# First norm of a two-layer transformer kernel: GpSimd normalizes, ScalarE evicts head pair 0's keys and queries

### What does this kernel compute?

```python
x = x + L0_attn(layernorm(x))     # c_q = x@W_dq, Q = c_q@W_uq; c_kv = x@W_dkv, K = c_kv@W_uk, V = c_kv@W_uv
                                  # 16 heads of 64, D_C = 256, causal softmax, out @ W_o
x = x + L0_moe(layernorm(x))      # 8 experts, gates under 0.1 dropped
x = x + L1_attn(layernorm(x))     # 16 heads, full softmax
x = x + L1_group_attn(layernorm(x))   # 64 of 128 groups of 16 rows; their output is added to those rows
```

### What does the change do?

VectorE's part of the stage is reduced to the statistics; GpSimd applies the norm. Keys and queries of head pair 0 are made inside the stage, block by block, in banks 4 and 5, and evicted by ScalarE; VectorE only squares them. GpSimd's memsets come before the norm, the accumulating transfers of the second sequence after it, and the load of `w_l0o` that waits for them goes in among the masks.

```diff
-            order = [("k", q) for q in range(4)] + [("q", q) for q in range(4)]
+            order = [(kind, q) for q in range(4) for kind in "kq"]
...
+    def pool_norm(self, po, s, g):
+        po.wait_ge(self.f_o32, s - 1, 1)
+        po.wait_ge(self.a_rs, s, g)
+        for t in (2 * g, 2 * g + 1):
+            po.wait_ge(self.a_tr, s, t - 4) if t >= 4 else None
+            po.go(po.e.tensor_scalar(
+                self.pl(P5 + (t % 4) * 1024, 1024), self.x(t),
+                self.mv[:, 2 * t:2 * t + 1], self.rs[:, t:t + 1],
+                ALU.subtract, ALU.mult)).then_inc(self.a_xn.sem)
...
         for i in plan.masked:
+            if s and i == plan.masked[32]:
+                po.wait_ge(self.d_acc, s - 1, GS - 1)
+                po.dma(self.pl(P2, 8192), self.d["w_l0o"], self.d_w0o)
...
             if s == 0:
+                self.pool_ones(po, 0)
+                self.pool_ones(po, 1)
                 po.wait_ge(self.d_x[0], s, 0)
                 po.dma(self.pl(P4, 4096), self.d["w_l0a"], self.d_w0a)
+                for g in range(5):
+                    self.pool_norm(po, s, g)
+                po.dma(self.pl(P1 + 8192, 6144), self.d["w_l0b"], self.d_w0b)
+                for g in range(5, 8):
+                    self.pool_norm(po, s, g)
+                po.wait_ge(self.d_w0b, s, 0)
+                po.dma(self.pl(P2, 8192), self.d["w_l0o"], self.d_w0o)
+            else:
+                po.wait_ge(self.f_v, s - 1, 1)
                 self.pool_ones(po, 0)
                 self.pool_ones(po, 1)
-                po.wait_ge(self.d_x[5], s, 0)
-                po.dma(self.pl(P1 + 8192, 6144), self.d["w_l0b"], self.d_w0b)
-                po.wait_ge(self.d_w0b, s, 0)
-            else:
+                for g in range(8):
+                    self.pool_norm(po, s, g)
                 self.pool_add_groups(po, s - 1)
-                self.pool_ones(po, 0)
-                self.pool_ones(po, 1)
-                po.wait_ge(self.d_acc, s - 1, GS - 1)
-            po.dma(self.pl(P2, 8192), self.d["w_l0o"], self.d_w0o)
             self.pool_masks(po, s)
...
+    KQ_AT = ({8: (0, 1), 10: (2, 3)}, {4: (0,), 6: (1,), 8: (2,), 10: (3,)})
     def pe_pre(self, pe, s):
...
+            for b in self.KQ_AT[min(s, 1)].get(k, ()):
+                pe.wait_ge(self.a_cev, s, 4 * b + 3)
+                for kind in "kq":
+                    self.pe_fill_whole(pe, s, 0, (kind, 0, b))
...
+    def fill_bank(self, L, g):
+        first = L == 0 and g[0] in "kq" and g[1] == 0
+        return (4 if first else 6) + self.plan[L].groups[g] % 2
...
     act_pre:
+            for b in self.KQ_AT[min(s, 1)].get(k, ()):
+                for kind in "kq":
+                    g = (kind, 0, b)
+                    ac.wait_ge(self.t_fl[0], s, self.plan[0].groups[g])
+                    ac.go(ac.e.activation(
+                        self.kq_at(0, g), self.bank(self.fill_bank(0, g)), AF.Copy,
+                        bias=0.0, scale=1.0 if kind == "k" else 0.125)
+                        ).then_inc(self.t_fe[0].sem)
...
     dve_pre:
             dv.wait_ge(self.d_x[g], s, 0)
+            dv.wait_ge(self.a_xn, s, 2 * g - 7) if g >= 4 else None
             self.dve_stats(dv, g, self.a_stat)
-            dv.wait_ge(self.a_rs, s, g)
-            for t in (2 * g, 2 * g + 1):
-                dv.wait_ge(self.f_o32, s - 1, 1)
-                dv.wait_ge(self.a_tr, s, t - 4) if t >= 4 else None
-                self.dve_apply(dv, t, self.pl(P5 + (t % 4) * 1024, 1024), 0,
-                               self.a_xn)
...
     dve_attention:
-            self.dve_fill(dv, s, L, [g])
+            if L == 0 and g[0] in "kq":
+                self.dve_norm_use(dv, s, L, g)
+            else:
+                self.dve_fill(dv, s, L, [g])
```

More of the change, by code:

```diff
@@ L1090, in fill_ready @@
             pe.wait_ge(self.d_w0b, s, 0)
-            pe.wait_ge(self.a_cev, s, 15)
+            pe.wait_ge(self.a_cev, s, 4 * m + 3 if kind in "kq" else 15)
         elif kind in "kq":
@@ L1133, in fill_banks_free @@
         elif L == 0:
-            pe.wait_ge(self.a_tev, s, 15)
+            pe.wait_ge(self.f_o32, s - 1, 1)
         else:
@@ L1168, in pe_fill_whole @@
         for h in range(2 if kind == "v" else 1):
-            out = self.bank(6 + f % 2, 256 if kind == "v" else 512, 256 * h)
+            out = self.bank(self.fill_bank(L, g), 256 if kind == "v" else 512, 256 * h)
             for c in range(m):
@@ L1268, in pe_attention @@
         for g in plan.init:
+            if L == 0 and g[0] in "kq":
+                continue
             if L == 1 and g == ("k", 0, 3):
```

### What does the profiler show before the change?

The page is one execution under the profiler, slowest core; times in us unless marked ns, Lnnn a source line. Parts: engine busy times, 40 slices in busy tenths (PEclk is TensorE's granted clock), DMA queues, the critical chain, the costliest instruction groups (busy, mean ns, idle before and its releaser), DMA issues.

```text
span 3248.4 us, 56620 instructions; the slowest of 8 cores (3229.7 to 3248.4 us)
## 1 busy us (share of the span) xinstructions
PE 3024.3 (93%) x23396; PEld 1378.3 (42%) x23396; DVE 1736.5 (53%) x3212; ACT 1950.0 (60%) x2371; POOL 186.8 (6%) x362
## 2 busy tenths in 40 slices
PE   5999899999989999999879998999999899999997
PEld 3333354444444444433433333544444444444333
DVE  6666685444643343335657667864446434333365
ACT  3999870000249999994249998600003599999921
POOL 0111100000000000000021211000000000000000
PEclk9999999999999999999989999999999999999999
DMA  7011224410001111132981111323100011111234
GB/s 167 25 31 31 47 38 72 73 27 1 1 10 30 33 28 33 31 57 71 243 160 30 32 31 44 60 54 65 27 1 1 19 25 34 27 33 31 57 75 136
DMA packets 82342, 161.48 MB, mean 50 GB/s; under 512 B 45570, under 2 KB 45698, under 8 KB 78244
## 3 DMA queue, kind: packets, MB, share of 16 engines
q0 software_dynamic: 12768, 86.58, 15.6%
q1 hardware_dynamic: 69316, 71.28, 7.5%
HBM read 208.73 MB, written 25.69 MB: 72 GB/s over the span
## 4 chain that ended last, share of the span: by engine, by line
PE 75%; ACT 10%; DVE 8%; DMA 3%; issue 3%; POOL 0%; SPq 0%; DVEq 0%; ACTq 0%
PE ps L1376 25%; PE ps L1257 17%; PE ps L1203 12%; PE ps L1224 8%; ACT pool L1692 6%; PE ps L1172 2%; PE ps L1466 2%; PE ps L1080 2%; DMA z<-pool 1%; ACT pool L1737 1%; DVE pool L2005 1%; PE ps L1055 1%; DVE pool L1862 1%; PE ps L1451 1%; DMA pool<-row_sums 1%
## 5 line engine op out<-in xcount | busy, mean ns | idle before, releaser
L1692 ACT ACTIVATE pool<-ps,negc 128x1024 bf16<-128x1024 f32 (+3 forms) x1664 | 1612.4, 1093 | 66.3 <-PE ps L1224 63.7
L1257 PE MATMUL ps<-pool 64*128 64x512 bf16 (+2 forms) x6656 | 996.4, 366 | 32.3 <-DVE pool L2005 13.3
L1376 PE MATMUL ps<-pool 128*128 128x512 bf16 x4096 | 900.2, 380 | 6.1 <-DVE xres L2155 6.1
L1203 PE MATMUL ps<-pool 64*128 64x512 bf16 (+1 forms) x5520 | 656.4, 332 | 12.1 <-DVE nrm L1953 4.6
L1224 PE MATMUL ps<-pool 64*128 64x512 bf16 (+3 forms) x3328 | 615.2, 367 | 32.6 <-ACT pool L1692 29.4
L1376 PEld LDWEIGHTS ps<-pool 128*128 128x128 bf16 x4096 | 395.3, 98 | 490.7 <-issue 15.8
L2155 DVE SCALAR_TENSOR_TENSOR xres<-ps,w,xres 128x512 f32<-128x512 f32 x512 | 379.1, 750 | 388.6 <-PE ps L1376 388.4
L1257 PEld LDWEIGHTS ps<-pool 64*128 64x128 bf16 x6656 | 309.9, 94 | 424.0 <-PE ps L1257 123.7
L1632 ACT ACTIVATE lnv<-mv,cst 128x2 f32<-128x2 f32 x48 | 14.4, 300 | 655.4 <-DVE mv L1858 655.4
L1203 PEld LDWEIGHTS ps<-pool 64*128 64x128 bf16 x5520 | 265.2, 94 | 256.3 <-PE ps L1203 20.5
L1224 PEld LDWEIGHTS ps<-pool 64*128 64x128 bf16 x3328 | 161.9, 94 | 271.8 <-ACT pool L1692 169.5
(11 more groups left out here) (181 smaller groups left out, 1831.3 us busy)
## 6 DMA issues: line engine op xcount, KB each, us to landing
pool<-row_sums SPq DMA_DIRECT2D x256, 128.0 KB, 2.9
pool<-w_exp POOLq DMA_DIRECT2D x16, 2048.0 KB, 15.4
xres<-x SPq DMA_DIRECT2D x16, 1024.0 KB, 16.9
out<-xres SPq DMA_DIRECT2D x16, 1024.0 KB, 9.0
pool<-w_l1qk POOLq DMA_DIRECT2D x16, 512.0 KB, 6.0
out<-pool POOLq DMA_DIRECT2D x16, 512.0 KB, 35.8
pool<-w_l0o POOLq DMA_DIRECT2D x2, 2048.0 KB, 15.8
z<-pool SPq DMA_DIRECT2D x256, 2.0 KB, 1.7
```

What stands on the lines that cost most here:

```text
L1203: ins = pe.go(pe.e.matmul(out, lhsT, rhs, start=j % (2 * m) == 0, stop=j % (2 * m) == 2 * m - 1, tile_position=(64 * half, 0)))
L1257: ins = pe.go(pe.e.matmul(self.bank(4 + h, w, c0), self.pl(self.vbuf(pair) + kt * VT + (hp % 2) * 192 + h * 64, 128, 64 * q, 64 * q + 64), ...
L1376: ins = pe.go(pe.e.matmul(self.bank(b), self.pl(P1 + c * 2048 + t * 128, 128), self.pl(self.EXPERT_AT[ex] + c * 1024 + nh * 512, 512), sta ...
L1692: ac.go(ac.e.activation(at[:, :, c0:512], src, AF.Exp, bias=self.negc[:, hp % 2:hp % 2 + 1], scale=1.0)).then_inc(self.t_ex[L].sem)
```

### How long did it take before?

| | |
|---|---|
| time, median of 3 | 3249.33 us |
| the profiled execution: its own time | 3249.97 us |
| its span on the slowest core (cores 3229.7 to 3248.4) | 3248.4 us |
| TensorE matmul busy | 3024.3 us (93%) |
| ScalarE busy | 1950.0 us (60%) |
| VectorE busy | 1736.5 us (53%) |
| GpSimd busy | 186.8 us (6%) |
| granted TensorE clock, mean by core | 0.981 to 0.985 |

### What did the forecast say?

TensorE was taken to bound the kernel and most of the changed stage. Terms 4.4 + 5.6 + 7.3 + 3 - 4 - 4 = 12.3, plus a little from the clock, gave 14 us off 3249.3: 3235 us, range 3220 to 3251.

### Did it help?

New time over old: 1.0171, so slower.

The changed kernel takes 3307.24 us (median of 4 runs, 3304.68 to 3308.53) against 3250.69: a ratio of 1.0171, 95% interval 1.0158 to 1.0183. It is 1.7% slower, some 56 us, where 14 us less were forecast.

What follows compares the result with a forecast made beforehand.

Steps and rivals of the forecast that it cites:

- GpSimd's time per tile: Both norm stages: GpSimd normalizes a 1024-element tile in 1.3 to 1.8 us, first tiles about 2 us later per sequence; 4 us lost.
- the late transfers: Second sequence: accumulating transfers start some 20 us later and reach into attention, costing 4 us.
- the serial evictions and squares: End of the norm stage: VectorE's evicting and squaring of head pair 0's keys and queries shortens, removing 6.4 and 7.6 us.
- keys and queries made earlier: Norm stage between its down-projections: these groups lengthen it by an estimated 2 us each time, leaving net 4.4 and 5.6.
- The stall of 7.3 us: Second sequence's norm: two VectorE applications took 8.96 us beside GpSimd's transfer issue and memsets, otherwise some 1.6; 7.3 us go.
- VectorE's freed time: Second sequence's norm: VectorE, freed for statistics, starts the first product perhaps 3 us earlier.
- strongest way to a slower kernel: GpSimd takes 3 us a tile, outlasting a block's products, and late accumulation stalls the first contexts: 3262 us.

### Why was the prediction wrong?

The kernel got 1.7% slower (3307.2 against 3250.7 us) because GpSimd takes 3.8 us to normalize a tile, and because the accumulating transfers behind its norm then reach into the attention. The first cost 33.4 us in the two norm stages, net of what the rest of the change gains there, the second 23.4 us in the attention of sequence 1. The forecast had put the stages at 16.3 us gained and the transfers at 4 us lost; the two misses, 49.7 and 19.4 us, make up 69 of the 70 us between the forecast and the measured time.

**The failing step: GpSimd's time per tile.** The prediction took a GpSimd memset of 2048 bfloat16 elements (1823 ns) for its yardstick and made of it "at least 0.9 us; I estimate 1.3 to 1.8" for a tile of 1024, so that sixteen would fit under the matmuls and only the first tiles would come 2 us later in each sequence. The instruction took 3.78 us (3768 to 4217 ns, 32 of them), against 0.81 to 0.86 on VectorE. Cut to one operation it still took 2.86 us. A memset reads nothing and converts nothing; it was a lower bound, and the step from bound to estimate rested on no row. Four tiles are then 15.1 us, and with 3.5 us of waiting for ScalarE's reciprocal deviation a block in the middle of the stage came after 19 us instead of 10.5, while TensorE waited. With VectorE applying the norm again and all else left, the first stage fell from 100.9 to 76.2 us and the second from 88.2 to 59.9, so GpSimd's norm itself costs 53 us where 4 were put down, and the kernel was back at the old time (ratio 1.0012, interval 0.9994 to 1.0031). The Trainium skill, GPSIMD Engine Reference, section "4.1 Engine selection", holds elementwise work for VectorE's and calls one-input operations on GpSimd roughly line-rate; the first half this trace supports, the second it doesn't: 3.78 against 0.81 us is 4.7 times, and the measurement decides.

**The mis-sized term: the late transfers.** The prediction said that the accumulating transfers start "some 20 us later" and cost 4 us. Counted from the last eviction before the stage they started 8.6 us after it in the kernel before and 68.5 us after it in the changed one, 60 later, since the slow norm stood in front of them. The last of them landed at 1758.3 us, 39 us into the attention. The first block's three row-sum transfers took 10.28 + 9.28 + 9.72 = 29.3 us in the chain, where some 6 are usual, and attention in sequence 1 grew by 23.4 us. Without the transfers it took 738.3 us, as before. The size doesn't hang on the slow norm: with VectorE's norm and the transfers behind it they started 33 us later than in the kernel before, and the attention took 766.7 us; with the transfers early it took 740.4. The row that the prediction leaned on, one row-sum transfer of 8.56 us in the kernel before, was misread: the accumulating transfers had landed by 1686.9 us, and what was under way from 1694.2 to 1702.7 was the 2 MB load of the output projection's weights. In the kernel without any accumulating transfers a row-sum transfer behind that load still took 7.80 us. So the row gave no price for accumulating transfers that reach into the attention.

**What was right.** Taking the serial evictions and squares off the end of the stage was put at 6.4 and 7.6 us in the two sequences; from the last product's start to the first exponential it went from 21.4 to 14.5 and from 21.4 to 14.1 us, so 6.9 and 7.3. That keys and queries made earlier lengthen the stage by 2 us each time was a little dear in the first sequence (with VectorE's norm the last product came 11.0 us after the third, instead of 9.7) and too dear in the second (31.9 us from the first to the last product, against 31.7 with the memsets alone moved). The stall of 7.3 us between VectorE's applications and GpSimd's memsets is real: with the memsets ahead of the transfers the second stage was 7 us shorter.

**What was half right or wrong besides.** That this stall goes off the kernel holds only with the rest of the change. Moved alone, the memsets changed nothing (ratio 1.0009, interval 0.9998 to 1.0019), as GpSimd's first mask stood behind its own wait for the accumulation. VectorE's freed time was to start the second sequence's first product 3 us earlier: with GpSimd's norm it began 24.7 us after the last eviction instead of 13.9, and with VectorE's norm put back at 13.9 again.

**The rest of the change is a gain.** With VectorE's norm and the transfers early, keys and queries inside the stage, memsets and weight load moved, the kernel is 0.44% faster than before (ratio 0.9956, interval 0.9940 to 0.9971). The prediction named a strongest way to a slower kernel with close to the two mechanisms that came (GpSimd at 3 us a tile, the late accumulation stalling the attention's first contexts), but priced it at 3262 us, 45 less than measured.

What stays open: why one operation costs 2.86 us on GpSimd, whether by the float32 reading, the conversion or the operand per partition. It wasn't tried. What the small transfers and the large ones share, so that the small ones wait, is open too. The +2.7 us at the end of the span are within the spread of the cores.

### What carries over to other kernels?

Before work goes to another engine, its time there has to come from a row of the same kind of instruction on that engine, reading, converting and with the same operands; a memset gives only a floor. An engine that works in order carries everything behind the moved work along: ask what its queue issues next, when that will now start, and what small transfers or masks then stand behind it. A stall removed in one place is worth what the next wait leaves of it; look for the wait that would end at the same moment.

### What did the runs show of the hardware?

GpSimd's tensor_scalar, 128x1024 float32 to bfloat16, takes 3.78 us with two operations and 2.86 with one. With two, 30 of the 32 executions on the slowest core lie within 0.02 us, also those beside VectorE's statistics.

A GpSimd memset and a VectorE tensor_scalar, both in SBUF, slow each other. Alone, two memsets took 3.54 to 3.6 us and a pair of VectorE's applications 1.53; side by side 9.59 us for the two memsets and 8.96 for the pair. The issue of 16 GpSimd transfers (14 to 15 us) beside the same applications left their pairs at 1.53 to 1.63. The Trainium skill, SBUF — State Buffer, section "SBUF: two separate sides", describes a port pair shared by VectorE's faster modes and GpSimd and held for a whole instruction, so that the other blocks; that the two hold each other up agrees with it, though which mode VectorE ran in no run here shows. The size is larger than waiting in turn would make it: the four instructions' own times add up to 5.2 us (an estimate from the rows above), and they took 10.7 together, from 1629.95 to 1640.64 us.

A 2 KB transfer that takes 1.7 us as a rule took 8.6 to 10.7 us while transfers of 512 KB or 2 MB issued by GpSimd were under way (5.9 us in the kernel with early transfers), and in a chain of three small ones, the last of 128 KB, the delay came three times.
